# Moving statistics, tile copies and additions in the in-order programs of a fused layer kernel

## The edit

Three engines' programs are reordered; no instruction is added or removed. On VectorE the statistics and the column arithmetic of the second batch's first four tiles move from ahead of the four `counters` to behind the first four `soft_in`, where those of the later groups are. On ScalarE some copies and one `below` move a few calls forward or back. On GpSimd `add_below` calls move ahead of weight loads and of `r_parts(4)` and `r_parts(5)`.

```diff
--- before.py
+++ after.py
@@ -684,10 +684,6 @@
                 row_total(b, g)
             row_counters(b)
             whole_sums(b)
-            if b == 0:
-                for i in range(4):
-                    stats(1, i, i % 2, loads_before(i, False))
-                column_math(0)
             for k in range(4):
                 counters(b, k)
             if b == 0:
@@ -696,10 +692,9 @@
                 for q in range(4):
                     soft_in(b, t, q)
                 if b == 0:
-                    if t > 0:
-                        for i in range(4 * t, 4 * t + 4):
-                            stats(1, i, i % 2, loads_before(i, False))
-                        column_math(t)
+                    for i in range(4 * t, 4 * t + 4):
+                        stats(1, i, i % 2, loads_before(i, False))
+                    column_math(t)
                     normalise(4 * t)
                     normalise(4 * t + 1)
                 e.wait_ge(q_full[0], 4 * b + t + 1)
@@ -788,19 +783,19 @@
         normalise(0)
         inv_root(1)
         normalise(1)
+        transposed(0, 0)
         inv_root(2)
-        transposed(0, 0)
         normalise(2)
+        transposed(0, 1)
         inv_root(3)
-        transposed(0, 1)
         normalise(3)
         r_root(0)
         transposed(0, 2)
         inv_root(4)
         normalise(4)
         transposed(0, 3)
+        r_copy(0, 0)
         inv_root(5)
-        r_copy(0, 0)
         normalise(5)
         transposed(0, 4)
         r_root(1)
@@ -817,9 +812,9 @@
         below(0, 1)
         transposed(0, 7)
         r_copy(0, 2)
+        below(0, 2)
         inv_root(9)
         normalise(9)
-        below(0, 2)
         below(0, 3)
         transposed(0, 8)
         r_root(3)
@@ -849,9 +844,9 @@
         transposed(0, 13)
         normalise(14)
         below(0, 10)
-        below(0, 11)
         transposed(0, 14)
         normalise(15)
+        below(0, 11)
         below(0, 12)
         transposed(0, 15)
         gelu_table()
@@ -925,40 +920,40 @@
         r_parts(1)
         r_parts(2)
         add_below(0, 1)
+        load_u1()
         r_parts(3)
         add_below(0, 2)
-        load_u1()
         add_below(0, 3)
         add_below(0, 4)
         load_v1(0)
+        add_below(0, 5)
         r_parts(4)
-        add_below(0, 5)
         load_v1(1)
+        add_below(0, 6)
         load_v1(2)
-        add_below(0, 6)
+        add_below(0, 7)
         load_v1(3)
+        add_below(0, 8)
         r_parts(5)
-        add_below(0, 7)
         load_u2(0)
-        add_below(0, 8)
         load_u2(1)
         add_below(0, 9)
         load_u2(2)
+        add_below(0, 10)
         load_u2(3)
-        add_below(0, 10)
         load_w2(0)
+        add_below(0, 11)
         load_w2(1)
-        add_below(0, 11)
         load_w2(2)
+        add_below(0, 12)
         load_w2(3)
-        add_below(0, 12)
         load_w2(4)
+        add_below(0, 13)
         load_w2(5)
-        add_below(0, 13)
         load_w2(6)
         load_w2(7)
+        add_below(0, 14)
         e.dma_start(out=v2sb[:, :].rearrange("p (c r) -> p c r", c=2), in_=v2v).then_inc(v2_in, 16)
-        add_below(0, 14)
         add_below(0, 15)
         e.wait_ge(b2_in, 16)
```

## The program it belongs to

```python
xn = _layernorm(x, axis=-1)
# attention part
sq = jnp.sum(data * data, axis=-1, keepdims=True)          # data = xn
normed = data * jax.lax.rsqrt(jnp.maximum(sq, 1e-12))
sim = jnp.einsum('bnd,bmd->bnm', normed, normed)
counter = jnp.sum(jax.nn.relu(sim), axis=-1, keepdims=True)
counter = jax.nn.softplus(counter @ W1 + b1)
out = jnp.concatenate([data, counter], axis=-1) @ W2
# feed-forward part
P = jnp.einsum('bsd,dr->bsr', x, U1)                       # x = xn
H = jax.nn.gelu(jnp.einsum('bsr,rf->bsf', P, V1) + b1)
Q = jnp.einsum('bsf,fr->bsr', H, U2)
return jnp.einsum('bsr,rd->bsd', Q, V2) + b2
# result: x + attention part + feed-forward part
```

## Where the time went without the edit

| what | value |
|---|---|
| median of 3 runs | 680.14 us |
| the profiled execution | 679.74 us, span of its slowest core 678.2 us |
| busy, share of the span | TensorE 94%, VectorE 47%, ScalarE 56%, GpSimd 28% |
| granted TensorE clock, 100 to 120, 120 to 140, 140 to 160 us | 1.00, 0.74, 1.00 |
| TensorE busy in the same stretches | 19.38, 9.03, 19.84 us of 20 |
| TensorE waits before 240 us, in all | normalised tiles of ScalarE 15.3 us (5 times, longest 11.3), VectorE's counter copy 11.5 (once), transposed tiles 3.3 (4 times) |
| GpSimd busy, 60 to 70, 70 to 80, 80 to 90, 90 to 100 us | 9.15, 9.97, 9.96, 9.98 us of 10 |
| share of the 16 DMA engines, 100 to 120, 120 to 140 us | 1.05, 0.32 |

### Its profile

One profiled execution on the slowest core, in us unless ns is written; L12 is line 12 of the kernel. 1 busy time (PEld: TensorE's weight loads), 2 busy tenths in 40 slices (PEclk: granted clock), 3 DMA queues, 4 the chain that ended last, 5 costly groups with the idle time before them and its releaser, 6 DMA issues.

```text
span 678.2 us, 10538 instructions; the slowest of 8 cores (675.3 to 678.2 us)
## 1 busy us (share of the span) xinstructions
PE 640.4 (94%) x3217; PEld 307.0 (45%) x3280; DVE 316.6 (47%) x673; ACT 382.1 (56%) x550; POOL 187.7 (28%) x170
## 2 busy tenths in 40 slices
PE   1899899399999999999999999999999999999998
PEld 1555444144444444444445544444444444444443
DVE  4786377563375366428533434634351325136131
ACT  4987746176388257718842343478247608825750
POOL 1037994001500330051024666300240051024001
PEclk9999999699999999999999999999999999999999
DMA  8828999410543354145415000000240051024003
GB/s 239 288 41 136 148 249 173 130 63 31 187 158 124 109 203 125 63 163 179 156 65 184 1 1 0 2 1 1 92 157 1 0 187 63 1 93 156 1 1 123
DMA packets 25269, 69.42 MB, mean 102 GB/s; under 512 B 2688, under 2 KB 7808, under 8 KB 25216
## 3 DMA queue, kind: packets, MB, share of 16 engines
q1 hardware_dynamic: 12384, 43.02, 19.8%
q0 software_dynamic: 12688, 25.69, 15.7%
q10 hardware_dynamic: 144, 0.03, 0.0%
HBM read 61.40 MB, written 16.78 MB: 115 GB/s over the span
## 4 chain that ended last, share of the span: by engine, by line
PE 84%; DVE 4%; issue 4%; ACT 3%; DMA 3%; POOL 1%; ACTq 0%; DVEq 0%; SPq 0%; POOLq 0%
PE s L386 16%; PE s L400 16%; PE q L354 16%; PE s L346 15%; PE s L317 12%; PE s L393 4%; DMA stage<-x 3%; PE s L329 2%; PE tb L280 1%; DVE csum L558 1%; POOL cf L905 1%; ACT xT L720 1%; ACT scaled L764 1%; ACT xntok L746 1%; PE tb L338 1%
## 5 line engine op out<-in xcount | busy, mean ns | idle before, releaser
L872 ACT ACTIVATE hb<-s,fb1c 128x512 bf16<-128x512 f32 x256 | 172.3, 689 | 112.9 <-PE s L346 112.9
L354 PE MATMUL q<-hb,u2sb 128*128 128x512 bf16 x501 | 147.2, 381 | 0.6
L346 PE MATMUL s<-pT,v1sb 128*128 128x512 bf16 x502 | 147.0, 380 | 0.5
L317 PE MATMUL s<-xT 128*128 128x512 bf16 (+3 forms) x626 | 120.6, 350 | 4.5 <-ACT xT L720 3.3
L386 PE MATMUL s<-w2sb,xT 128*128 128x512 bf16 x502 | 116.2, 379 | 0.5
L400 PE MATMUL s<-w2sb,cf 128*128 128x512 bf16 x500 | 115.7, 379 | 0.6
L977 POOL DMA_DIRECT2D out<-stage x31 | 17.8, 574 | 353.0 <-DVE stage L617 346.5
L617 DVE TENSOR_TENSOR stage<-s,stage 128x512 f32<-128x512 f32 x64 | 42.0, 688 | 124.2 <-PE s L400 124.2
L968 POOL TENSOR_TENSOR stage<-stage,b2b 128x1024 f32<-128x1024 f32 x32 | 76.1, 2380 | 60.2 <-DMA stage<-x 41.8
L317 PEld LDWEIGHTS s<-xT 128*128 128x128 bf16 x640 | 60.2, 99 | 61.4 <-issue 5.1
L905 POOL TENSOR_TENSOR cf<-cf,scaled 128x512 f32<-128x512 f32 (+2 forms) x72 | 77.5, 1094 | 23.6 <-ACT scaled L764 23.1
(11 more groups left out here) (74 smaller groups left out, 464.4 us busy)
## 6 DMA issues: line engine op xcount, KB each, us to landing
stage<-x SPq DMA_DIRECT2D x80, 512.0 KB, 4.5
out<-stage POOLq DMA_DIRECT2D x31, 512.0 KB, 3.1
w2sb<-W POOLq DMA_DIRECT2D x8, 512.0 KB, 24.3
v1sb<-V POOLq DMA_DIRECT2D x4, 512.0 KB, 8.3
u2sb<-U POOLq DMA_DIRECT2D x4, 512.0 KB, 8.8
b2b<-b SPq DMA_DIRECT2D x1, 512.0 KB, 13.7
u1sb<-U POOLq DMA_DIRECT2D x1, 512.0 KB, 7.6
v2sb<-V POOLq DMA_DIRECT2D x1, 512.0 KB, 32.1
```

The source lines that it names most:

```text
L317: ins = e.matmul(sbank[bank][:, 0:w], own[:, dc * 512 + s_ * 128:dc * 512 + (s_ + 1) * 128], other[:, dc * 512:dc * 512 + w], start=(dc == ...
L346: ins = e.matmul(sbank[bank][:, :], v1sb[:, rc * 4096 + fc * 128:rc * 4096 + (fc + 1) * 128], pT[t][:, rc * 512:(rc + 1) * 512], start=(rc ...
L354: ins = e.matmul(qbank[rc][:, :], u2sb[:, fc * 256 + rc * 128:fc * 256 + (rc + 1) * 128], hbf[fc % 4][:, :], start=(fc == 0), stop=(fc == 31))
L872: e.activation(out=hbf[fc % 4][:, :], in_=sbank[bank][:, :], func=AFT.Gelu_apprx_tanh, bias=fb1c[:, fc:fc + 1]).then_inc(s_free[bank], 1)
```

## A guess before measuring

The prediction took TensorE to bound the kernel (busy 94% of the span), so only its gaps count. Its terms, 13.6 - 3.5 - 1.5 + 1.5, gave about 10 us, hence 670 us, range 665.5 to 676.5.

## Timing with the edit

Faster: a run takes 1.4% less time than it did.

The kernel after takes 670.14 us (median of 4 runs, 669.98 to 670.77), the kernel before on the same chip 679.9 us. The ratio is 0.9857, 95% interval 0.9839 to 0.9874: 9.8 us faster. In some executions the cores of one die or of both show a lower granted clock and the kernel takes 2 to 18% longer; these are left out, and every kernel's time given here is the median of its other runs. The profiled execution's slowest core has a span of 668.4 us.

A forecast was written before the change was run, and what follows sets the result against it.

The forecast's parts named there:

- Gap and slow stretch worth 13.6 us: At VectorE's counter copies out of PSUM: TensorE's 11.49 us gap and the slow matmuls after it go, about 13.6 us.
- A new gap of 3.5 us: At the second batch's first normalised tiles, ready at 146 to 147: TensorE, done at 142.8, waits; 3.5 us come back.
- 1.5 us for the low clock behind it: Behind TensorE's new gap at the second batch's normalised tiles: perhaps 1 to 2 us of low clock, summed as 1.5.
- The ramp at 1 to 2 us: In the ramp, where TensorE loses 2.09 us to a tile behind GpSimd's additions: earlier additions return 1 to 2 us.
- ScalarE's copies at nothing: On ScalarE: its moved copies were put at nothing in the time.
- The way to 682 us: Second batch's tiles land in 8 to 9 us twice running; TensorE waits some 12 us; chance of slower 0.03.

## Afterwards

### Why the prediction was right, and where its sizes were off

**Main cause.** The kernel became faster because VectorE's copy of the spread counters out of PSUM no longer stands behind the second batch's statistics. TensorE, which needs the emptied bank for its third spread, had waited 10.6 to 12.7 us for that copy and then ran its next matmuls at half the clock. With the statistics moved behind the copies on VectorE, and nothing else changed, the time fell from 679.93 to 673.77 us and the wait was gone on every core.

**Gap and slow stretch worth 13.6 us: right.** VectorE's statistics ahead of the copy waited for a tile whose slot came free only once the first statistics were taken, and whose load then took 8.1 us. The stretch from the first feed-forward matmul to the second batch's first transpose was 50.17 us before and 36.26 us where no gap was left at all, so the old gap with its slow matmuls cost 13.9 us.

**A new gap of 3.5 us: right in place and cause, too small.** The prediction let TensorE wait at the second batch's first transposes for tiles that VectorE normalises, as their statistics now come late. The gap measured 4.8 us (median of eight cores). The steps were those forecast: softplus inputs 10.0 us (116.91 to 126.94), two statistics 3.0, then loads that start only there, then 5.3 us of column arithmetic. Counted from the first spread's matmuls, the counter copies ended 0.6 us later than forecast (7.0 us instead of 6.4), and the fourth tile took 5.1 us to arrive, not 4.5. With two of the four statistics put ahead of the counter copies, into idle time of VectorE, the gap vanished and the time was 662.71 us. All four are still taken there, so the gap came from starting them, and with them two loads, behind the softplus inputs, and not from the work as such.

**1.5 us for the low clock behind it: right.** From that transpose to the first product with the counters took 4.28 us instead of 2.62 in the median, 1.7 more (1.3 to 2.9 on single cores).

**The ramp at 1 to 2 us: right in cause, too small.** The prediction had TensorE wait for a tile that ScalarE makes behind GpSimd's additions. Starting the additions earlier gave 2.6 us up to the first feed-forward matmul: the 2.1 us wait for a normalised tile, and on five of eight cores 0.7 us for a bank of the projection. The gain is that of GpSimd's reordering: with it and VectorE's but without ScalarE's, the time was 670.42 us, as good as the whole change. With ScalarE's and GpSimd's reordering but VectorE's old order it was 677.86 us beside 679.93. Either ScalarE's or GpSimd's reordering takes the 2.1 us wait away; only with GpSimd's does that shorten the kernel.

**ScalarE's copies at nothing: right only beside GpSimd's reordering.** Added to the whole of the rest they change 670.42 to 670.14 us. Added to VectorE's reordering alone they cost 3.8 us (673.77 to 677.60), which the prediction did not foresee: TensorE then waits 3.6 us in the projection for banks that ScalarE empties behind GpSimd's additions, and runs at half the clock behind that wait.

**The sum.** The terms at the counters came to 13.9 - 4.8 - 1.7 = 7.4 where 8.6 had been forecast (13.6 - 3.5 - 1.5), the ramp to 2.6 where 1.5 had been; the errors cancelled, and the 670 us owe a part of their closeness to that. The way to 682 us needed loads of 8 to 9 us twice in a row. In the kernel before, at 111 to 120 us, the DMA engines were full (share 1.06), with weights being loaded, and the two tiles took 8.1 and 9.1 us; in the stretch where the loads are now, from 125 us on, the share is 0.05 to 0.68 and they took 3.5 and 5.1 us.

### What to carry to other kernels

On an engine that runs in written order, a release that the busiest engine waits for goes ahead of work that itself waits for a transfer; but that work's first transfers should be started in idle time that is already there, or the wait comes back at its own consumer (here as a gap of 4.8 us where one of 11.8 had been). Price a moved block by its whole chain, loads included, against the time the busiest engine needs to reach the next thing it wants from it. Changes in two engines that feed each other are to be tried together and apart: here ScalarE's reordering was worth nothing with GpSimd's and cost 3.8 us without it.

### What the runs showed of the hardware

One multiplication of 128x16 on VectorE took 6.4 to 8.1 us, by the core, while GpSimd did eight additions of 128x512 in SBUF without a break, and 0.175 us in the second batch, with the additions done. With a weight load's issue between the fourth and the fifth addition it took 3.17 us and ended within that issue; begun in such an issue it took 0.93 us. Four multiplications of 128x512 took 3.17, 5.71 or 11.94 us, by where they fell among the additions. GpSimd pays too: its last four additions in the kernel after, beside those multiplications, take 6.44 us, the four before them, of the same kinds, 4.40 us. The Trainium skill, "GPSIMD Engine Reference", section 1, lists GpSimd's SBUF interfaces as shared with VectorE, with contention against VectorE's instructions that have two SBUF inputs; the traces agree, for these are of that kind. That this contention is the cause was read from the timelines; no run changed it by itself.
